# Eight slices of another tile for the convolution's tap products, and a layer norm five groups later in one queue

**Profile.** The page is one execution under the profiler, slowest core; times in us unless marked ns, Lnnn a source line. Parts: engine busy times, 40 slices in busy tenths (PEclk is TensorE's granted clock), DMA queues, the critical chain, the costliest instruction groups (busy, mean ns, idle before and its releaser), DMA issues. The chain is left out here.

```text
span 1649.2 us, 21121 instructions
## 1 busy us (share of the span) xinstructions
PE 1339.1 (81%) x7104; PEld 788.8 (48%) x7148; DVE 1040.9 (63%) x1565; ACT 822.6 (50%) x1142; POOL 610.9 (37%) x478
## 2 busy tenths in 40 slices
PE   4176686887787788874898997888799999999996
PEld 1031242343234334454434344342268888888886
DVE  2387996999699898137362642724667554455446
ACT  3567767746774562212485774766543222222221
POOL 3288787678766765020000000000113322323233
PEclk8676787999897999887899998999999999999998
DMA  5143442333243331000000000000031322232111
GB/s 172 41 152 107 159 145 92 127 129 127 79 142 121 124 128 64 0 21 0 2 1 2 1 2 3 1 2 30 3 113 47 118 87 93 87 88 62 57 64 57
DMA packets 67477, 117.65 MB, mean 71 GB/s; under 512 B 7712, under 2 KB 17184, under 8 KB 67360
## 3 DMA queue, kind: packets, MB, share of 16 engines
q1 hardware_dynamic: 67360, 116.19, 21.5%
HBM read 109.61 MB, written 6.55 MB: 70 GB/s over the span
## 5 line engine op out<-in xcount | busy, mean ns | idle before, releaser
L1258 ACT ACTIVATE probs<-banks 128x1024 f32<-128x1024 f32 (+3 forms) x320 | 269.0, 895 | 152.2 <-PE banks L1504 89.6
L551 DVE TENSOR_TENSOR_SCAN h<-decay,h_last,banks 128x512 f32<-128x512 f32 x256 | 324.3, 1267 | 1.4 <-ACT decay L312 0.9
L223 POOL TENSOR_TENSOR h<-h,c_rep 128x1024 f32<-128x1024 f32 x128 | 302.2, 2362 | 51.7 <-DVE h L551 43.7
L709 PE MATMUL banks<-du,pick 128*128 128x512 f32 x256 | 156.1, 635 | 104.9 <-DVE h L551 81.0
L1662 POOL TENSOR_TENSOR e_h_lo<-e_hid,e_h_hi 128x512 fp32r<-128x512 f32 x96 | 124.2, 1294 | 300.1 <-ACT e_h_hi L1689 300.1
L312 ACT ACTIVATE decay<-decay,a_rep 128x512 f32<-128x512 f32 x256 | 177.5, 717 | 106.6 <-DMA decay<-step_sizes 105.7
L1682 ACT ACTIVATE e_silu<-banks 128x512 f32<-128x512 f32 x96 | 57.4, 598 | 298.3 <-PE banks L1835 298.3
L541 DVE TENSOR_TENSOR banks<-banks,b_rep 128x512 f32<-128x512 f32 x256 | 173.1, 677 | 47.7 <-PE banks L709 46.8
L1724 DVE TENSOR_TENSOR e_gu<-e_silu,banks 128x512 f32<-128x512 f32 x96 | 65.9, 687 | 173.0 <-PE banks L1835 169.7
L1501 PE MATMUL banks<-qT,kT 128*128 128x512 bf16 (+3 forms) x596 | 158.0, 359 | 17.7 <-ACT probs L1258 12.7
L1514 PE MATMUL banks<-probs,v_pad 128*32 128x512 f32 (+3 forms) x1280 | 153.0, 552 | 0.0
(11 more groups left out here) (252 smaller groups left out, 2650.6 us busy)
## 6 DMA issues: line engine op xcount, KB each, us to landing
decay<-step_sizes SPq DMA_DIRECT2D x256, 256.0 KB
e_c_ring<-routing_weights SPq DMA_DIRECT2D x64, 192.0 KB, 2.8
e_c_ring<-routing_weights SPq DMA_DIRECT2D x64, 128.0 KB, 3.0
step_sizes<-v SPq DMA_DIRECT2D x4, 1024.0 KB, 4.9
e_c_ring<-routing_weights SPq DMA_DIRECT2D x64, 64.0 KB, 2.5
gu_raw<-in_gu_wT_dram SPq DMA_DIRECT2D x4, 768.0 KB, 4.8
e_gu_raw<-in_gu_wT_dram SPq DMA_DIRECT2D x4, 768.0 KB, 5.3
x_tok<-in_x_dram SPq DMA_DIRECT2D x4, 512.0 KB, 7.7
```

Source lines behind the costliest of these rows:

```text
L223: pool.tensor_tensor(h[:, Q % HELD, j:j + 2, :], h[:, Q % HELD, j:j + 2, :], c_rep[:, c % 2:c % 2 + 1, :].broadcast_to([P, 2, CHUNK]), ALU ...
L551: dve.tensor_tensor_scan(h[:, Q % HELD, j, :], decay[:, K % DECAYS, :], banks[:, U + K % 4, :], h_last[:, column(K)], ALU.mult, ALU.add).t ...
L709: pe.matmul(banks[:, U + K % 4, :], pick[:, j % 2, i, :], du[:, s, j // 2, :], start=True, stop=True).then_inc(s_uf, 1)
L1258: act.activation(probs[:, u % RING, 2 * hp:2 * hp + 2, off:], banks[:, 2 * (w % 2):2 * (w % 2) + 2, off:], ACT.Exp).then_inc(s_exp, 1)
```

**Timings so far.**

| | before |
|---|---|
| median of 3 runs | 1649.9 us (1648.98 to 1649.96) |
| profiled execution's own time / span | 1651.04 us / 1649.2 us |
| TensorE matmul busy | 1339.1 us (81%) |
| VectorE busy | 1040.9 us (63%) |
| ScalarE busy | 822.6 us (50%) |
| GpSimd busy | 610.9 us (37%) |
| scan L551, 256 of them | 324.3 us, 1267 ns each |
| multiply by B L541, 256 | 173.1 us, 677 ns each |
| multiply by C L223, 128 | 302.2 us, 2362 ns each |

**Task.**

```
x = layernorm(x + state_space(x));  x = layernorm(x + mlp(x))
# inside state_space, 512 channels, 16 states each:
xc = silu(conv1d(x_inner, 4 taps) + conv_b)
dt, B, C = x_proj(xc)
h  = exp(dt * A) * h + (dt * xc) * B        # scan over tokens
y  = sum(h * C) + D * xc;  out = (y * silu(z)) @ out_proj
# mlp: silu(x W1) * (x W3), Hadamard transform, W2
```

**Change tried.** From chunk 1 on, a tap product goes into one of the eight slices of `hid`, the MLP's tile of hidden units, instead of one of two slices of `taps`, and waits for the add seven products or more before. Products of chunk 3 on first wait for the MLP of two chunks before. `taps` then holds only the normalised input. ScalarE's instruction for the MLP's last norm moves from group 5 to group 10.

```
+        def tap_at(M):
+            return taps[:, M % 2, :] if M < EK * (TAPS - 1) else hid[:, M % HK, :]
...
-                    pool.tensor_tensor(cv[:, e, :], cv[:, e, :], taps[:, M % 2, :], ALU.add).then_inc(s_conv, 1)
+                    pool.tensor_tensor(cv[:, e, :], cv[:, e, :], tap_at(M), ALU.add).then_inc(s_conv, 1)
...
-                        act.wait_ge(s_conv, k * EK * (TAPS - 1))
+                        if k == 1:
+                            act.wait_ge(s_conv, EK * (TAPS - 1))
...
-                    if e == 0:
-                        act.wait_ge(s_xnT, (k + 1) * DK)
-                    if M >= 2:
-                        act.wait_ge(s_conv, M - 1)
-                    act.activation(taps[:, M % 2, :], x_hist[:, e, tap:tap + CHUNK], ACT.Copy, scale=conv[:, e, tap:tap + 1]).then_inc(s_tap, 1)
+                    if k == 0:
+                        if e == 0:
+                            act.wait_ge(s_xnT, DK)
+                        if M >= 2:
+                            act.wait_ge(s_conv, M - 1)
+                    else:
+                        if k >= 3 and e == 0:
+                            act.wait_ge(s_down, 4 * (k - 2))
+                        act.wait_ge(s_conv, max(M - HK + 1, EK * (TAPS - 1)))
+                    act.activation(tap_at(M), x_hist[:, e, tap:tap + CHUNK], ACT.Copy, scale=conv[:, e, tap:tap + 1]).then_inc(s_tap, 1)
...
-                        if c >= 2 and u == 5:
+                        if c >= 2 and u == 10:
                             layer_norm(c - 2, 1, s_keep)
```

**Forecast.** VectorE's scans were taken to bound the stage, except about groups 22 to 30 of each turn, where ScalarE comes late. Gains of 2.5 + 1.2 + 1.2, about 5 us, gave 1645 us, 8 times in 10 between 1640 and 1649.

**Outcome.** The kernel needs nearly the same time, 0.42% less.

| | before | after |
|---|---|---|
| median of 5 runs | 1649.96 us | 1642.63 us |
| range | 1648.98 to 1652.90 us | 1639.06 to 1643.87 us |
| profiled execution's own time / span | 1651.04 / 1649.2 us | 1642.63 / 1640.8 us |
| ratio after / before | | 0.9958, 95% interval 0.9946 to 0.9969 |

The kernel became faster by 7.3 us; the interval is 5.1 to 8.9 us (0.0031 and 0.0054 of 1650). The time lies in the range forecast and 2.4 us under the point.

What follows compares the result with a forecast made beforehand.

Steps and rivals of the forecast that it cites:

- ScalarE's 26.5 us of waits for the adds: Whole stage: the change removes these waits, most costing nothing, since ScalarE only has to be in time for the gates.
- The first turn, the term that was mis-sized: First turn's convolution: outputs end at about 140.5 instead of 142.9 us, so VectorE gains about 2.5 us.
- The part on the add: First turn: GpSimd's last add, ending at 138.8 us, moves at most 0.5 us, having waited for its product.
- the slip in the sum: First turn: add at 138.8 us, moved at most 0.5, then 1.3 and 1.15 us, written as about 140.5 us.
- The second and third turns: Gates of these turns: 1.2 us gained in the third, 0.70 behind the norm and up to 0.5 ahead; second taken alike.
- The mechanism forecast: Third turn: ScalarE's norm waits for the root, done at 410.9 us whatever happens to the products; 1.2 us goes.
- The norm's move: MLP's last norm on ScalarE: frees it from a 4.22 us wait where VectorE isn't waiting for it; gains nothing.
- The danger seen in it: Group 10, third and fourth turns: 2.08 us norm ends after VectorE's group 13 residual is due; about 4.2 us added, 1654 us.

**Why the prediction held, and where its terms were off.**

**What made the kernel faster.** The main cause is that ScalarE no longer waits for GpSimd's adds ahead of the gates and outputs of the convolution. With the eight slices alone, the norm left in its old place, the kernel took 1642.6 us beside 1648.8 us of the kernel before in the same batch; with the norm's move alone it took 1649.2 us. Most of the gain lies in the first turn: with the slices there alone the kernel took 1644.6 us, 4.2 us less than before.

**Which waits cost something.** The prediction said that most of ScalarE's 26.5 us of waits for the adds cost nothing, and that VectorE pays only at groups 22 to 30 of a turn (a turn has 64 groups, with one scan each). This held: all these waits of the products went, and the median fell by 7.3 us. In the profiled executions the scans gained 7.1 us (4.22 + 0.81 + 2.08) between groups 20 and 28 of three turns. The rest of the last scan's lead of 8.7 us lies ahead of the first product (0.98 us), where the two kernels do the same work, and in steps of either sign elsewhere, 0.65 us together. Such steps, of up to 1.0 us, stand also between the kernel before and the one with the norm's move alone, in a turn where these two do the same work; nothing here ties them to the change.

**The first turn, the term that was mis-sized: 2.5 us forecast, 4.2 us measured.** The forecast let the last add move by at most 0.5 us, and the convolution's last outputs end one table load (1.3 us) and two outputs (1.15 us) behind it. These terms put the end of the outputs at 140.75 us, 2.2 us earlier than before; 140.5 and 2.5 us were written down. The part on the add held: it ended at 137.27 us, which is 138.41 us with this execution's lead of 1.14 us at group 20 added back, and 0.40 us before its old 138.81 us. But ScalarE, once ahead, had loaded the table (133.24 us) and made one of the two outputs, whose own adds were done (134.54 us), before that add; behind it came only the other one, 0.63 us long, started 0.04 us after. So 0.67 us followed the add, where 2.45 us were put down, and the outputs ended 3.9 us earlier (137.94 + 1.14 = 139.08 us against 142.94 us). The last 0.4 us came behind the outputs: from their end to VectorE's next multiplication 4.07 us passed, and 4.44 us before, with TensorE's work in between. The step that failed is taking the work of the waiting engine as all behind the event that it waits for. That the 2.5 us came no further off is in part luck, as the slip in the sum made it larger.

The Trainium skill, "ScalarE: Activation LUTs", section "What ACT_TABLE_LOAD costs", tells that a table load is an instruction of the engine of its own, some 1283 ns long; the trace agrees, with 1.28 us. The same section adds a drain and comes to about 2.66 us for a switch; here the load began 0.02 us after the work before it (133.22 us) and the first activation 1.30 us after the load did (133.24 to 134.54 us), and the measurement decides.

**The second and third turns: 1.2 us each forecast, 1.3 us each measured at the gate.** The mechanism forecast was that the norm's root in GpSimd's queue holds ScalarE there whatever the products do, so that only the product's wait of 0.70 us behind the norm goes and up to 0.5 us ahead of it. It held. ScalarE stood 4.63 and 5.47 us at the root after the change, and VectorE still waited 3.28 and 4.12 us for the gate (4.54 and 5.25 us before). In the third turn the norm began 0.03 us after the root and not 0.50 us, and the 0.70 us went. The scans gained 1.26 and 1.25 us from group 20 to group 24, right behind the gate.

By group 28 this had become 0.8 and 2.1 us, for another reason: how fast TensorE ran at one pair of products behind the gate. These are the second and the third turn before the change:

```profile
276.91 1.10 PE L717 MATMUL banks<-xc,skip_diag 128*128 128x512 f32 x2
...
429.13 1.79 PE L717 MATMUL banks<-xc,skip_diag 128*128 128x512 f32 x2
```

And these are the same two turns after it:

```profile
270.26 1.55 PE L727 MATMUL banks<-xc,skip_diag 128*128 128x512 f32 x2
...
421.58 1.02 PE L727 MATMUL banks<-xc,skip_diag 128*128 128x512 f32 x2
```

In all four places TensorE had stood still for 4.3 to 4.5 us and then worked at a granted clock of 0.50 (1.2 GHz); over the pair the mean was 0.93, 0.57, 0.65 and 1.00, and behind it 1.00 (2.4 GHz). VectorE's wait for TensorE just behind went from 2.16 to 2.62 us in the second turn and from 2.85 to 2.12 us in the third, as much as the pair's time changed. What set the moment at which the clock rose stays open, and so does whether it has to do with the change.

With the root put two groups earlier in GpSimd's queue on top of the change, VectorE's waits for the gate vanished and the kernel took 1628.8 us. Its gain over the kernel before between groups 20 and 28 became 5.1 us in the second turn and 7.0 us in the third. That is 9.2 us more than with the change alone. Another 2.3 us came at these groups of the fourth turn; the rest of the 13.8 us between the two kernels lies in the lead ahead of the first product and in steps elsewhere, and was not followed up.

**The norm's move.** The forecast was that it brings nothing, as ScalarE's 4.22 us at that root let nobody wait. The kernel with this move alone took 1649.2 us, ratio 0.9998 (0.9987 to 1.0009). The danger seen in it, that VectorE's residual waits for the later norm, showed there with 0.4 us; with the eight slices in all turns beside it, it did not show.

**What to carry to other kernels.**

A buffer of two slices between two engines ties the faster to the slower. Its waits in the profile are worth only what the engine that sets the pace pays for them (here 26.5 us of waits gave 7.3 us), and that is read at the places where that engine stands still. Before pricing a removed wait, look for the next event in the same queue, here a norm's root behind which most of VectorE's wait stayed in two turns. And let the freed engine do ahead of that event, in the forecast too, all that does not depend on it.

The root started 9.2 us after its inputs were ready, as it stood behind other work in GpSimd's queue. Moved a little forward it gave 13.8 us on top of the buffer, more than the buffer itself; what it would give without the buffer was not run.
